# The bias rows of an attention weight fold, summed by VectorE and over partitions by products with ones

**Profiler page.** The page is one execution under the profiler, slowest core; times in us unless marked ns, Lnnn a source line. Parts: engine busy times, 40 slices in busy tenths (PEclk is TensorE's granted clock), DMA queues, the critical chain, the costliest instruction groups (busy, mean ns, idle before and its releaser), DMA issues.

```text
span 648.3 us, 11295 instructions
## 1 busy us (share of the span) xinstructions
PE 639.7 (99%) x4023; PEld 559.0 (86%) x4023; DVE 454.5 (70%) x1271; ACT 239.4 (37%) x515; POOL 132.8 (20%) x263
## 2 busy tenths in 40 slices
PE   8999999999999999999999999999999999999998
PEld 4787888879787899999999998888889889889888
DVE  5977676767747376876876866777776767767553
ACT  5423233332324343434444444343332332333321
POOL 1213040332102323432332322211010110100100
DMA  7480011000000000000000000000000000000001
GB/s 248 135 261 1 2 51 48 2 1 0 1 0 1 1 1 1 2 2 1 1 2 1 2 2 1 1 2 1 8 27 33 1 32 32 0 32 0 33 1 66
DMA packets 17020, 16.73 MB, mean 26 GB/s; under 512 B 1744, under 2 KB 16464, under 8 KB 16976
## 3 DMA queue, kind: packets, MB, share of 16 engines
q1 hardware_dynamic: 15600, 14.33, 6.7%
q10 hardware_dynamic: 1376, 1.84, 0.8%
HBM read 11.96 MB, written 4.19 MB: 25 GB/s over the span
## 4 chain that ended last, share of the span: by engine, by line
PE 90%; DVE 5%; ACT 1%; DMA 1%; issue 1%; ACTq 0%; DVEq 0%
PE s L320 38%; PE q L768 20%; PE q L1517 8%; PE s L1490 7%; PE s L1438 3%; PE q L1438 3%; PE q L1504 3%; PE q L291 2%; DMA moe_raw_gu<-in_w_up 1%; PE q L300 1%; PE q L333 1%; DVE moe_gu L608 1%; DVE moe_hid L614 1%; DVE moe_h_lo L619 1%; PE s L1016 1%
## 5 line engine op out<-in xcount | busy, mean ns | idle before, releaser
L320 PE MATMUL s<-xt_hi,gu_hi 128*128 128x512 f32 x384 | 123.5, 402 | 0.0
L517 ACT ACTIVATE moe_h_hi<-moe_hid 128x512 fp32r<-128x512 f32 x96 | 60.7, 632 | 167.1 <-DVE moe_hid L614 166.7
L320 PE MATMUL s<-xt_lo,gu_hi 128*128 128x512 f32 x384 | 120.9, 395 | 0.1
L320 PE MATMUL s<-xt_hi,gu_lo 128*128 128x512 f32 x384 | 120.6, 395 | 0.0
L608 DVE TENSOR_TENSOR moe_gu<-moe_sg,s 128x512 f32<-128x512 f32 x96 | 65.7, 685 | 72.2 <-PE s L320 40.0
L768 PE MATMUL q<-dn_hi,moe_h_hi 128*128 128x256 f32 x384 | 109.5, 285 | 1.5 <-DVE moe_h_lo L619 1.2
L768 PE MATMUL q<-dn_hi,moe_h_lo 128*128 128x256 f32 x384 | 106.9, 278 | 0.0
L768 PE MATMUL q<-dn_lo,moe_h_hi 128*128 128x256 f32 x384 | 106.9, 278 | 0.0
L320 PEld LDWEIGHTS s<-xt_lo,gu_hi 128*128 128x128 f32 x384 | 72.0, 187 | 17.7 <-DVE xt_lo L248 0.4
L320 PEld LDWEIGHTS s<-xt_hi,gu_lo 128*128 128x128 f32 x384 | 72.0, 187 | 17.5
L320 PEld LDWEIGHTS s<-xt_hi,gu_hi 128*128 128x128 f32 x384 | 68.7, 188 | 15.2 <-issue 0.5
(11 more groups left out here) (228 smaller groups left out, 1064.6 us busy)
## 6 DMA issues: line engine op xcount, KB each, us to landing
x<-in_x SPq DMA_DIRECT2D x7, 512.0 KB, 3.5
out<-x SPq DMA_DIRECT2D x7, 512.0 KB, 2.9
moe_raw_gu<-in_wq SPq DMA_DIRECT2D x3, 512.0 KB, 7.7
moe_raw_gu<-in_proj SPq DMA_DIRECT2D x3, 512.0 KB, 4.7
wq_proj<-in_w_down SPq DMA_DIRECT2D x1, 768.0 KB, 10.8
moe_raw_gu<-in_w_gate ACTq DMA_DIRECT2D x1, 640.0 KB, 7.1
moe_raw_gu<-in_w_up ACTq DMA_DIRECT2D x1, 640.0 KB, 8.9
wk<-in_wk SPq DMA_DIRECT2D x1, 512.0 KB, 4.0
```

What stands on the lines that cost most here:

```text
L320: last = self.nc.tensor.matmul(out, self.w[a][:, k, block_of], b[:, par, k, :], start=i == 0, stop=i == len(terms) - 1)
L517: nc.scalar.activation(h_hi[:, par, fb, :], hid[:, fb % 2, :], ACT.Copy).then_inc(hi_done, 1)
```

**Starting point.**

| what | value |
|---|---|
| median of 3 runs | 650.13 us (650.07 to 650.5) |
| the profiled execution | 650.07 us, span 648.3 us |
| TensorE busy | 639.7 us (99%) |
| VectorE, ScalarE, GpSimd busy | 454.5, 239.4, 132.8 us |
| Silu of a block, L513; its high part, L517 | 588 and 632 ns |
| granted TensorE clock | 1.00 |

**Task.**

```python
x = x + 0.5 * ffn(layernorm(x))
# attention: 16 heads of 128, keys and values in 4 groups, tiled; scores over all heads together
Q = x @ WQ.T + bQ
K = tile(x @ WK.T + bK);  V = tile(x @ WV.T + bV)
attn = softmax(where(causal, -inf, Q @ K.T)) / sqrt(128)
x = x + (attn @ V) @ proj          # of layernorm(x)
x = x + 0.5 * ffn(layernorm(x))
```

**Modification.** Instead of the 24 matmuls of the two bias rows, VectorE multiplies each group's matrix by its bias, one value for each partition, and adds the four groups (12 dependent operations). ScalarE and VectorE split the result of 522 columns into high and low parts, and TensorE sums over partitions with a matrix of ones: 2 matmuls for each row. VectorE does the query row and the statistics of the first attention tokens ahead of block 2 of the last chunk, and their normalisation, the value row and the logits' row ahead of block 4; the statistics and the normalisation stood behind the last block before.

```diff
@@ gpsimd, behind the last token weights
-                for n in ("proj", "bv", "bq", "wk", "wq", "wv", "proj_r"):
+                after.rstd_of(pool, 0)
+                for n in ("proj", "wk", "wq", "wv", "proj_r"):
                     fold.part_low(pool, n)
-                after.rstd_of(pool, 0)
@@ scalar, last chunk
-                    fold.part_high(act, "bv", [(att_in, 16 * 9)])
-                    fold.part_high(act, "bq", [(bq_folded, R - 1)])
...
                 hi(c, par, 4)
+                if last and fold is not None:
+                    fold.rows_high(act)
                 silu(c, 5)
@@ vector, last chunk
                     fold.proj_t_low(dve, 1, misc_ps)
+                    for sem_, value in ((att_in, 16 * 9), (bq_folded, R - 1), (wk_ready, 2), (folded, 2 * (R - 1))):
+                        dve.wait_ge(sem_, value)
+                    fold.query_row(dve)
+                    after.statistics(dve, 0)
...
                 elif fold is not None:
+                    after.normalise(dve, 0)
+                    fold.value_row(dve)
                     fold.proj_routed(dve, misc_ps)
+                    fold.value_logits_row(dve)
                 gate_up(c, 4)
...
             low(CHUNKS - 1, 1, FB - 1)
             if fold is not None:
-                after.statistics(dve, 0)
-                after.normalise(dve, 0)
+                fold.rows_low(dve)
                 fold.dve(dve, ident)
@@ class Fold
+    def add_rows(self, dve, out, weights, scale):
+        for g in range(NG):
+            if g == 0:
+                ins = self.nc.vector.tensor_scalar(out, weights(g), scale(g), None, ALU.mult)
+            else:
+                dve.wait_ge(self.rows_done, self.rows_n)
+                ins = self.nc.vector.scalar_tensor_tensor(out, weights(g), scale(g), out, ALU.mult, ALU.add)
+            self.rows_n += 1
+            ins.then_inc(self.rows_done, 1)
+
+    def rows_high(self, act):
+        act.wait_ge(self.rows_done, 3 * NG)
+        self.nc.scalar.activation(self.rows_hi, self.rows, ACT.Copy).then_inc(self.rows_hi_done, 1)
+
+    def rows_low(self, dve):
+        dve.wait_ge(self.rows_hi_done, 1)
+        self.nc.vector.tensor_tensor(self.rows_lo, self.rows, as_f32(self.rows_hi), ALU.subtract).then_inc(self.rows_lo_done, 1)
@@ Fold.pe
-        for n in ("bq", "wk"):
-            pe.wait_ge(self.part_lo[n], 1)
-        group(row_ps, pairs("bq", "wk", lambda x, g: x[:, g, :].broadcast_to([P, P]))).then_inc(self.row_made, 1)
+        pe.wait_ge(self.rows_lo_done, 1)
+        rows = (self.rows_hi, self.rows_lo)
+        group(row_ps, [(self.ones, r[:, 0:self.KW]) for r in rows]).then_inc(self.row_made, 1)
...
-        pe.wait_ge(self.part_lo["wq"], 1)
+        for n in ("wk", "wq"):
+            pe.wait_ge(self.part_lo[n], 1)
...
-        for n in ("bv", "proj", "wv", "proj_r"):
+        group(vbias_ps, [(self.ones, r[:, self.KW:]) for r in rows])
+        for n in ("proj", "wv", "proj_r"):
             pe.wait_ge(self.part_lo[n], 1)
-        group(vbias_ps, pairs("bv", "proj", lambda x, g: x[:, g, :].broadcast_to([P, P])))
```

More of the change, by code:

```diff
@@ L377, in moe_phase @@
             raw_rt = sb("raw_rt", [P, KD, E])
-            fold.router_in(raw_rt, (xt_hi, xt_lo), sb)
+            fold.router_in(raw_rt, raw_gu, (xt_hi, xt_lo), sb)
             x_in = prep.x_in
@@ L534, in chunk @@
                         fold.proj_t_high(act, k, misc_ps)
-                    fold.part_high(act, "bv", [(att_in, 16 * 9)])
-                    fold.part_high(act, "bq", [(bq_folded, R - 1)])
-                    fold.part_high(act, "wk", [(wk_ready, 2), (dn_made, CT * (CHUNKS - 1))])
+                    fold.part_high(act, "wk", [(att_in, 16 * 9), (wk_ready, 2), (dn_made, CT * (CHUNKS - 1))])
                     fold.part_high(act, "wq", [(folded, R - 1)])
@@ L898, in __init__ @@
         self.parts = {n: (sb(f"{n}_hi", [P, NG, c], F32R), sb(f"{n}_lo", [P, NG, c], F32R))
-                      for n, c in (("proj", XW), ("bv", 1), ("bq", 1))}
+                      for n, c in (("proj", XW),)}
         hi, lo = self.parts["proj"]
@@ L902, in __init__ @@
         self.proj_r = sb("proj_r", [P, NG, E])
-        names = ("wk", "wv", "wq", "proj", "bv", "bq", "proj_r")
+        names = ("wk", "wv", "wq", "proj", "proj_r")
         self.diag = sb("fold_diag", [P, D])
@@ L909, in __init__ @@
         self.proj_r_made, self.proj_r_done = sem("proj_r_made"), sem("proj_r_done")
+        self.rows_done, self.rows_hi_done, self.rows_lo_done = sem("rows_done"), sem("rows_hi_done"), sem("rows_lo_done")
         self.part_hi, self.part_lo = ({n: sem(f"{n}_{which}_done") for n in names} for which in ("hi", "lo"))
     def parts_in(self, h, xt):
+        c0 = NG * (self.KW + D)
+        self.rows_hi, self.rows_lo = (t[:, 0, :, :].rearrange("p f n -> p (f n)")[:, c0:c0 + self.KW + XW] for t in h)
         for n, c0, c in (("wk", 0, self.KW), ("wq", NG * self.KW, D)):
@@ L919, in raw @@
     def raw(self, n):
[L921 to L924, removed]
         if n == "proj_r":
@@ L931, in halves, with router_in @@
         return (hi[:, :, 0:D], lo[:, :, 0:D]) if n == "proj" else (hi[:, :, :], lo[:, :, :])
-    def router_in(self, raw_rt, xt, sb):
+    def router_in(self, raw_rt, raw_gu, xt, sb):
+        self.rows = raw_gu[:, :, :].rearrange("p k n -> p (k n)")[:, 0:self.KW + XW]
         self.proj_t_hi, self.proj_t_lo = (t[:, 0, :, :] for t in xt)
@@ L1000, in proj_routed, with query_row, value_row, value_logits_row @@
         self.nc.vector.tensor_reduce(self.proj_r[:, :, :], parts, AX.X, ALU.add).then_inc(self.proj_r_done, 1)
+    def add_rows(self, dve, out, weights, scale):
[7 more added lines that the diff above has]
+            ins.then_inc(self.rows_done, 1)
+    def query_row(self, dve):
+        self.rows_n = 0
+        bq, wk = self.aw["bq"], self.aw["wk"]
+        self.add_rows(dve, self.rows[:, 0:self.KW], lambda g: wk[:, g, :], lambda g: bq[:, 0, g:g + 1])
+    def value_row(self, dve):
+        bv, proj = self.aw["bv"], self.aw["proj"]
+        self.add_rows(dve, self.rows[:, self.KW:self.KW + D], lambda g: proj[:, g, :], lambda g: bv[:, g:g + 1])
+    def value_logits_row(self, dve):
+        bv = self.aw["bv"]
+        dve.wait_ge(self.proj_r_done, 1)
+        self.add_rows(dve, self.rows[:, self.KW + D:], lambda g: self.proj_r[:, g, :], lambda g: bv[:, g:g + 1])
+    def rows_high(self, act):
[4 more added lines that the diff above has]
+        self.nc.vector.tensor_tensor(self.rows_lo, self.rows, as_f32(self.rows_hi), ALU.subtract).then_inc(self.rows_lo_done, 1)
     def part_high(self, act, n, arrived):
```

**Outcome.** New time over old: 1.0174, so slower.

The changed kernel took 661.65 us (661.1 to 662.55, 4 runs) against 650.32 us for the kernel before on the same chip: 11.3 us slower, ratio 1.0174, 95% interval 1.0161 to 1.0188. The profiled execution took 661.1 us, its span is 658.9 us, 10.6 us longer than before.

A forecast was written before the change was run, and what follows sets the result against it. TensorE was taken to bound the kernel where the change acts: 650.1 us plus 7.8 of idling less 2.4 for 20 matmuls gave 655.5, and 1.2 lost on waking made 656.7 us, range 654.0 to 659.5.

The forecast's parts named there:

- TensorE starts the fold only behind the rows' low part, and waits although 20 matmuls are saved: Head of the fold: TensorE idles 7.8 us from 229.5 us until the rows' low part; 20 fewer matmuls save 2.4 us.
- The normalisation costs 1.38 us in its new place: VectorE behind the fourth product by the weights: normalisation 1.38 us, part of 4.0 us added there, partly covered by a wait.
- The query row and the statistics fit into VectorE's waits: VectorE: 4 operations of about 0.45 us and 1.9 us fall mostly into its waits at 217.8 and 222 us.
- TensorE loses 1.2 us on waking, as at the kernel's start: TensorE after its idle time: same loss as at its start, where ten 512-column matmuls took some 1.2 us more than needed.
- The rest is unchanged: ScalarE and everything behind the fold: they move along with the fold, with no time of their own in the sum.

**Why the prediction had the direction right and missed the size.**

The forecast was slower, 656.7 us with a range of 654.0 to 659.5; 661.65 us was measured, 11.3 us slower and not 6.4. The main cause of the loss is a long wait of TensorE, 14.0 us ahead of the fold (7.8 had been forecast), and it has two parts. The fold's first products, with a matrix of ones, now wait for the low part of the bias rows, the last thing that VectorE makes in this stretch: with those four products put at the end of the fold the kernel took 656.17 us, 5.5 less. And VectorE is late because its work with SBUF operands was held by GpSimd, above all the normalisation of the first attention tokens: with GpSimd's four long low parts cut to two columns it took 655.27 us, 6.4 less. With both undone it took 648.51 us, under the 650.0 us of the kernel before beside it. Behind the wait comes the clock: it had fallen to 0.50, which cost 2.6 us in the fold.

- *TensorE starts the fold only behind the rows' low part, and waits although 20 matmuls are saved.* Right. The chain now goes over the products, Silu and high parts of blocks 4 and 5 of the last chunk to the rows' low part at 240.9 us. The path from block 4's product, ahead of which the normalisation and the value row were put, was forecast at 7.2 us; it took 7.1 (233.78 to 240.86).
- *The normalisation costs 1.38 us in its new place.* This is the step that failed. It took 6.98 us, single operations up to 2.46 us, while GpSimd ran 128 by 1024 subtractions of 2.4 to 2.9 us back to back. The duration was taken from a place where GpSimd was idle. The change itself had put GpSimd's work there: its low parts now queue behind the moved inverse deviation. Without the long low parts the four operations took 1.38 us again and TensorE waited 7.9 us, where 7.8 had been forecast. So 6.2 us of waiting were missed here, 5.6 of them in the normalisation itself.
- *The query row and the statistics fit into VectorE's waits.* Right: TensorE's products ran to their end without a gap. These products came 2.45 us earlier than before; the product behind the added work started at 218.87 us, 1.6 us late against them, and the one after it, at 221.51 us, was in step again.
- *TensorE loses 1.2 us on waking, as at the kernel's start.* The direction was right, the size too small: the first 26 fold matmuls at the 1.2 GHz level took 5.7 us, 2.6 more than 0.12 us each. The start was a poor measure: there ten matmuls of 512 columns took 0.33 us each with the clock shown as 1.00.
- *The rest is unchanged.* Two small gains were missed. A low part of VectorE in the chunk before took 1.89 us before and 0.69 after, because GpSimd's low part of proj (203.80 to 206.19 us) had stood beside it and was moved. That low part stood in the chain of the kernel before, and its 1.89 us instead of 0.69 were the warning of the collision to come. And the second mixture took 1.1 us less; its cause is open. It stayed with the kernel in which only the normalisation was moved (177.78 us from first to last store) and was there in all that have the new rows (176.68 us), though its code is the same. So the total is nearer to the forecast than its parts: 6.2 us more waiting and 1.4 us more for the clock were missed on one side, these gains on the other.

The Trainium skill, SBUF — State Buffer, section "Who interferes with whom", says that VectorE and GpSimd share a port pair as an exclusive lock for a whole instruction: tensor_scalar can take it in a two-port mode, and an operation with two SBUF inputs needs its read side. The traces agree: the normalisation's tensor_scalar from SBUF to SBUF took 1.74 us a piece instead of 0.35, the low part with both inputs in SBUF 1.89 us instead of 0.69, and the product that reads PSUM 0.68 us either way.

The granted clock fell to 0.50 at 229.6 us, after 2.6 us of idle time, and stayed there until 246.7 us. By the Trainium skill, TensorE: Matmul & The Clock Gate, section "Part 1: The HAM clock gate", an idle TensorE falls to 1.2 GHz. The trace agrees.

Moving the normalisation alone, with the old matmuls for the rows, cost 2.3 us (652.64 us). Its four operations took 4.92 us there, but TensorE had 12 matmuls to do first and waited only 2.0 us. Putting it back alone and keeping the new rows gave 659.41 us: then the row operations met GpSimd, 5.79 us for three that take 1.54 alone.

**What to carry to other kernels.**

Before work is moved on VectorE, read GpSimd's timeline for the same microseconds: a duration taken where GpSimd is idle does not hold beside GpSimd's long operations, and moving one of the two may do no more than move the collision (659.41 us with the normalisation put back, 661.65 with it early). And when work is moved from the busiest engine to another, the busiest engine should ask for its result last: the same rows cost 5.5 us more at the head of the fold than at its end. Even that did not make the fold shorter here: without GpSimd's long low parts and with the rows at the end, TensorE took 8.8 us from the end of the gate and up products to the transposes, against 8.6 with the 20 matmuls.

**What the runs showed that was not expected.**

TensorE's clock can fall after the wait, when the engine already works. With the normalisation alone moved, TensorE waited 2.0 us and resumed at 231.73 us with 0.12 us a matmul; from 232.9 us they took 0.215 us, until 236.3. With extra matmuls in the changed kernel's wait it idled 1.85 us, and the clock fell to 0.50 only at 242.2 us, 0.3 us after it had resumed. With a wait of 1.8 us (rows last, GpSimd short) it did not fall at all in the profiled execution. Which it is varies between executions of one kernel: with the normalisation alone moved, three of six have a mean clock of 1.000 (652.35 to 652.46 us) and three 0.997 (652.83 to 653.46), and with rows last and GpSimd short it is seven and three of ten. What decides it was not settled here.

The operation scalar_tensor_tensor with both tensors in SBUF is held by GpSimd too, and even with 8 columns: three took 2.79 us instead of 0.84 (the changed kernel with the normalisation put back).
